# A 64-sequence decoder stack: one query product per attention, masked copies, norms on another engine, passed waits left out, new engine orders

## What was changed

Each attention makes one query product with the plain weights, and ScalarE writes the two or four copies from that one result, with a column of ones and zeros (`heads8`, `heads16`) as scale, so that the other heads' rows become zero. Queries, keys and values of one attention share one bank; in the first cross-attention ScalarE's query copies come after VectorE's copies of keys and values (`keys_read`). The norms go from GpSimd to VectorE. `wait_once` leaves out a wait for a bank, or for `silu_done` on TensorE, if the same engine has waited for that count or a higher one in the same body. The planner's times, urgencies and split points are new, and so the order of each engine.

```diff
-CELL_W = dict(edge=0, q=1, k=3, v=4, o=5)
+CELL_W = dict(edge=0, q=1, k=2, v=3, o=4)
...
-for _name, _n in (("ident", 128), ("tri", 128), ("onehot", 32), ("minus", 2), ("iota", 8), ("heads8", 2), ("neg_head", 4), ("sum9", 9), ("fill", P)):
+for _name, _n in (("ident", 128), ("tri", 128), ("onehot", 32), ("minus", 2), ("iota", 8), ("heads8", 2), ("heads16", 4), ("neg_head", 4), ("sum9", 9), ("fill", P)):
...
-        if what.cell is not None:
-            return ("pe", 0, 0.86), ("act", 1.09, 1.05)
-        return {0: (("pe", 0, 1.3), ("act", 0.65, 1.05), ("dve", 0.8, 0.6)),
-                1: (("pe", 0, 1.3), ("act", 1.09, 0.93)), 2: (("pe", 0, 0.86), ("act", 1.09, 1.05))}[what.n]
+        return {0: (("pe", 0, 0.65), ("dve", 0.88, 0.54), ("act", 0.6, 1.3)),
+                1: (("pe", 0, 0.65), ("act", 0.88, 1.8))}.get(what.n, (("pe", 0, 0.65), ("act", 0.88, 1.2)))
...
     if kind == "norm":
-        return ("pool", 0, 0.35),
+        return ("dve", 0, 0.34),
...
-        "ssd": (("pe", 0, 2.4), ("act", 0.86, 1.26), ("dve", 1.74, 1.28)),
+        "ssd": (("pe", 0, 2.38), ("act", 0.9, 1.2), ("dve", 1.72, 1.28)),
...
-        "gate": (("pe", 0, 0.1), ("dve", 0.4, 0.7), ("pool", 0.75, 0.6)),
-        "gates": (("act", 0, 0.23), ("pool", 0.25, 2.2)),
+        "gate": (("pe", 0, 0.1), ("dve", 0.4, 0.64), ("pool", 0.7, 0.36)),
+        "gates": (("act", 0, 0.21), ("pool", 0.25, 2.36)),
         "experts_up": (("pe", 0, 1.75), ("act", 1.09, 1.8), ("pool", 1.9, 2.62), ("dve", 2.75, 1.12)),
-        "experts_down": (("pe", 0, 3.9), ("dve", 1.9, 3.9), ("pool", 3.9, 0.86)),
+        "experts_down": (("pe", 0, 4.0), ("dve", 1.2, 4.8), ("pool", 4.9, 0.86)),
...
-    elif kind == "qkv" and what.heads == 16:
-        yield ("queries", what.n, s)
-        yield (kind, what.n, s)
...
     if kind == "qkv" and what is CROSS0:
-        return (0.0, 1, 1.0), (0.86, 2, 1.0)
-    if kind == "qkv" and what is SELF1:
-        return (0.0, 1, 0.5), (0.86, 1, 1.0)
+        return (0.0, 2, 0.8),
...
-URGENCY = dict(dt=10, gated=-10, scores=20, probs=-10, ssd_out=-5, lin1=-10, experts_down=-20)
+URGENCY = dict(ssd_out=-40, conv=-20, lin2=5, turn_x=20, conv_silu=-20, lin1=-10, turn_o=40, causal_p=-10, mask=40, project=20, norm=5)
...
-SPLIT = [INDEX[at] for at in (("qkv", CELLS[2]), ("qkv", CELLS[0]), ("qkv", CROSS1), ("qkv", SELF1))]
+SPLIT = [INDEX[at] for at in (("qkv", CELLS[5]), ("qkv", CELLS[4]), ("qkv", CELLS[1]), ("own_out", None))]
...
+        keys_read = [sem(f"keys_read{s}") for s in slots]
...
+            reached = {}
+
+            def wait_once(eng, signal, n):
+
+                if reached.get(signal.num, 0) < n:
+                    eng.wait_ge(signal, n)
+                    reached[signal.num] = n
+
             def arrived(eng, job):
 
                 b, n = body.turn[job]
-                eng.wait_ge(bank_full[b], n)
+                wait_once(eng, bank_full[b], n)
...
-                    eng.wait_ge(bank_read[b], n)
+                    wait_once(eng, bank_read[b], n)
...
-                        pe.wait_ge(bank_read[b], n - 1)
+                        wait_once(pe, bank_read[b], n - 1)
...
-                    pe.wait_ge(silu_done, body.silu[("conv_silu", 0, s)] + 1)
+                    wait_once(pe, silu_done, body.silu[("conv_silu", 0, s)] + 1)
...
                             else:
                                 wait_read(pe, ("project", n - 1, s))
                             wq, wk, wv = (cell_w[:, CELL_W[name], a.cell, :] for name in "qkv")
-                            wq = [cell_w[:, CELL_W["q"] + m, a.cell, :] for m in range(2)]
...
-                            wq = [w(f"q{n}")[:, m * P:(m + 1) * P] for m in range(a.per_group)]
-                            wk, wv = w(f"k{n}"), w(f"v{n}")
-                        if a.heads == 16:
-                            b = claim(("queries", n, s))
-                            for m in range(4):
-                                ins = mm(b[:, m * TOK:(m + 1) * TOK], wq[m], source)
-                            filled(ins, ("queries", n, s))
-                            b, o = claim((kind, n, s)), 0
-                        else:
-                            b, o = claim((kind, n, s)), 2 * P
-                            for m in range(2):
-                                mm(b[:, m * TOK:(m + 1) * TOK], wq[m], source)
-                        mm(b[:, o:o + a.keys], wk, src_k)
-                        filled(mm(b[0:a.keys, o + P:o + P + DM], src_v, wv), (kind, n, s))
+                            wq, wk, wv = w(f"q{n}"), w(f"k{n}"), w(f"v{n}")
+                        b = claim((kind, n, s))
+                        mm(b[:, 0:TOK], wq, source)
+                        mm(b[:, P:P + a.keys], wk, src_k)
+                        filled(mm(b[0:a.keys, 2 * P:2 * P + DM], src_v, wv), (kind, n, s))
...
-                        if a.heads == 16:
-                            wait_read(pe, ("queries", n, s))
...
-                    elif kind == "qkv" and what is CROSS0:
-                        b = arrived(act, ("queries", what.n, s))
-                        for m in range(4):
-                            ins = act.activation(queries_T(s, what)[:, m, :], b[:, m * TOK:(m + 1) * TOK], ACT.Identity,
-                                                 bias=col("bq0", m))
-                        read_out(ins, ("queries", what.n, s))
                     elif kind == "qkv":
+
                         a, job = what, (kind, what.n, s)
-                        if a is SELF1:
-                            b = arrived(act, ("queries", a.n, s))
-                            read_out(act.activation(queries_T(s, a), b[:].rearrange("p (m t) -> p m t", m=4), ACT.Copy),
-                                     ("queries", a.n, s))
-                            b, o = arrived(act, job), 0
-                            act.activation(keys_T(s), b[:, 0:TOK], ACT.Copy)
+                        b = arrived(act, job)
+                        if a is CROSS0:
+                            act.wait_ge(keys_read[s], 1)
+                        for m in range(a.per_group):
+                            bias = (0.0 if a is SELF1 else cell_bias[:, m, a.cell:a.cell + 1] if a.cell is not None else
+                                    col(f"bq{a.n}", m))
+                            ins = act.activation(queries_T(s, a)[:, m, :], b[:, 0:TOK], ACT.Identity, bias=bias,
+                                                 scale=const(f"heads{a.heads}")[:, m:m + 1])
+                        if a is CROSS0:
+                            read_out(ins, job)
                         else:
-                            b, o = arrived(act, job), 2 * P
-                            for i, dst in enumerate((queries_T(s, a)[:, 0, :], queries_T(s, a)[:, 1, :], keys_T(s))):
-                                n = TOK if i < 2 else a.keys
-                                bias = (cell_bias[:, i, a.cell:a.cell + 1] if a is not CROSS1 else
-                                        col("bq2", i) if i < 2 else col("bk2"))
-                                act.activation(dst[:, 0:n], b[:, i * TOK:i * TOK + n], ACT.Identity, bias=bias)
-                        read_out(act.activation(values(s, a)[0:a.keys, :, 0:a.dh],
-                                                b[0:a.keys, o + P:o + 2 * P].rearrange("p (h c) -> p h c", h=a.heads),
-                                                ACT.Copy), job)
+                            keys_bias = (0.0 if a is SELF1 else cell_bias[:, 2, a.cell:a.cell + 1] if a.cell is not None else
+                                         col(f"bk{a.n}"))
+                            act.activation(keys_T(s)[:, 0:a.keys], b[:, P:P + a.keys], ACT.Identity, bias=keys_bias)
+                            read_out(act.activation(values(s, a)[0:a.keys, :, 0:a.dh],
+                                                    b[0:a.keys, 2 * P:3 * P].rearrange("p (h c) -> p h c", h=a.heads),
+                                                    ACT.Copy), job)
...
-                    if kind == "norm":
-                        dst = {"x4": x_4[s], "xa": x_a[s], "x6": y[:, s, :]}.get(what, x_N[:, s, :])
-                        pool.wait_ge(rstd_ready[s], body.stats_count(s, what))
-                        pool.tensor_scalar(dst, y[:, s, :], mv[:, s, 0:1], rstd[:, s, 1:2], ALU.subtract,
-                                           ALU.mult).then_inc(x_norm[s], 1)
-                    elif kind == "mask":
+                    if kind == "mask":
...
-            dve.memset(cell_w[:, 1:3], 0.0)
...
+
+                def normalise(name, s, dst):
+                    dve.wait_ge(rstd_ready[s], body.stats_count(s, name))
+                    dve.tensor_scalar(dst, y[:, s, :], mv[:, s, 0:1], rstd[:, s, 1:2], ALU.subtract,
+                                      ALU.mult).then_inc(x_norm[s], 1)
...
+                    elif kind == "norm":
+                        dst = {"x4": x_4[s], "xa": x_a[s], "x6": y[:, s, :]}.get(what, x_N[:, s, :])
```

(37 more changed lines are left out.)

## The computation

```
x = ln(x + mamba_mixer(x))                       # conv, SSD, gate, out-projection
x = ln(x + xattn0(x, ctx, mask))                 # 16 heads of 8
x = ln(x + moe(x))                               # 8 experts, top 2
x = ln(x + attn1(x))                             # 16 heads of 8, causal after the softmax
x = ln(x + xattn1(x, ctx))                       # diagonal self part, 8 heads of 16, feed-forward
x = ln(x + cells(x))                             # 6 chained cells, each an attention of 8 heads of 16

# every attention:
q, k, v = x @ Wq + bq, src_k @ Wk + bk, src_v @ Wv + bv
score[h] = q[:, h] @ k[:, h].T / sqrt(dh)        # h: the dh columns of one head
out[:, h] = softmax(score[h]) @ v[:, h]
out = out @ Wo
```

## Baseline

| | |
|---|---|
| time, median of 3 runs | 7106.34 us (7104.47 to 7122.68) |
| the profiled execution | 7120.76 us, its span 7119.0 us |
| instructions | 193365 |
| mean granted TensorE clock | 0.927 of full speed |
| DMA | 44.71 MB, mean 6 GB/s |

### Profiler output for the unedited kernel

How to read it: one execution, slowest core, us unless ns; L and a number is a source line. 1 busy time by engine, 2 the same in 40 slices (tenths; PEclk the granted TensorE clock), 3 DMA queues, 4 the chain that set the end, 5 groups by cost and what they waited for, 6 DMA issues and landing times. The chain is left out here.

```text
span 7119.0 us, 193365 instructions
## 1 busy us (share of the span) xinstructions
PE 6111.4 (86%) x74851; PEld 4985.6 (70%) x74851; DVE 4400.2 (62%) x15011; ACT 4291.3 (60%) x12545; POOL 3805.2 (53%) x5065
## 2 busy tenths in 40 slices
PE   5888888888888888898888988889888888888887
PEld 4776777767777777677776777767777777777776
DVE  6558476574755747567475664747658476574753
ACT  4457475665756657566574655747566475665754
POOL 4546546364563645646456464654746546364561
PEclk8899999999999999899998999999899999999998
DMA  2000000000000000000000000000000000000000
GB/s 82 2 6 4 5 4 2 7 3 6 4 2 7 3 6 4 5 4 3 6 4 5 5 2 6 4 5 5 2 6 4 5 4 2 7 3 6 4 2 3
DMA packets 57330, 44.71 MB, mean 6 GB/s; under 512 B 30328, under 2 KB 55296, under 8 KB 55680
## 3 DMA queue, kind: packets, MB, share of 16 engines
q1 hardware_dynamic: 56320, 31.22, 1.6%
HBM read 27.00 MB, written 4.19 MB: 4 GB/s over the span
## 5 line engine op out<-in xcount | busy, mean ns | idle before, releaser
L821 PE MATMUL bank<-big 32*128 32x128 f32 (+6 forms) x20006 | 1509.6, 346 | 250.5 <-DVE big L1565 80.7
L1565 DVE SCALAR_TENSOR_TENSOR big<-bank,cols,big 128x127 f32<-128x127 f32 (+2 forms) x6144 | 1618.0, 345 | 52.1 <-ACT big L1187 52.0
L1642 DVE TENSOR_REDUCE top_score<-bank 128x2 f32<-128x256 f32 (+3 forms) x2304 | 939.6, 471 | 912.3 <-PE bank L821 909.4
L821 PEld LDWEIGHTS bank<-big 32*128 32x128 f32 (+3 forms) x20006 | 985.6, 194 | 540.3 <-issue 267.5
L1394 POOL TENSOR_TENSOR tanh_v<-tanh_v,big 128x512 f32<-128x512 f32 x768 | 987.7, 1286 | 559.2 <-ACT tanh_v L1198 444.3
L1395 POOL TENSOR_TENSOR big<-tanh_v,big 128x512 f32<-128x512 f32 x768 | 975.7, 1270 | 60.2
L1348 POOL TENSOR_SCALAR rstd<-mv 128x1 f32<-128x1 f32 x640 | 152.9, 239 | 1559.6 <-DVE mv L1517 1433.0
L1187 ACT ACTIVATE big<-bank,cols 128x128 f32<-128x128 f32 x2048 | 771.3, 468 | 260.6 <-PE bank L821 259.4
L1280 ACT ACTIVATE big<-bank 128x256 f32<-128x256 f32 (+2 forms) x2048 | 674.8, 417 | 349.2 <-PE bank L821 349.0
L821 PE MATMUL bank<-big,cell_w 128*128 128x128 f32 x3840 | 647.1, 304 | 104.9 <-issue 67.5
L821 PE MATMUL bank<-x_in_T,in_w 128*128 128x128 f32 x4608 | 695.5, 298 | 45.3 <-DVE big L1565 15.8
(11 more groups left out here) (177 smaller groups left out, 10946.4 us busy)
## 6 DMA issues: line engine op xcount, KB each, us to landing
x_in_T<-in_x_T SPq DMA_DIRECT2D x64, 64.0 KB, 3.0
big<-in_prep SPq DMA_DIRECT2D x1, 4096.0 KB
x_N<-in_x SPq DMA_DIRECT2D x64, 64.0 KB, 1.9
out_x<-y SPq DMA_DIRECT2D x64, 64.0 KB, 1.6
ctx_T<-in_ctx_T SPq DMA_DIRECT2D x64, 60.0 KB, 2.3
in_w<-in_w_in SPq DMA_DIRECT2D x1, 2320.0 KB
up_w<-in_up SPq DMA_DIRECT2D x1, 2048.0 KB
misc_w<-in_misc SPq DMA_DIRECT2D x1, 1860.0 KB
```

The costliest lines, as they stand in the source:

```text
L821: return pe.matmul(o, lhsT, rhs, start=start, stop=stop, skip_group_check=True)
L1565: ins = dve.scalar_tensor_tensor(out=v[:, t, back:], in0=b[:, t * P:(t + 1) * P - back], scalar=col("taps", TAPS * ch + TAPS - 1 - back), ...
L1642: read_out(dve.tensor_reduce(tops(s, a, j), b, AX, ALU.max), job)
```

## Measured

The edit saved 3.1% of the run time.

The changed kernel takes 6888.4 us (6876.57 to 6909.02, four runs) against 7105.59 us before: ratio 0.9692, 95% interval 0.9664 to 0.972, about 217 us less. The profiled execution took 6886.33 us, its span 6884.7 us against 7119.0 us.

A forecast was written before the change was run, and what follows sets the result against it. The prediction took TensorE to bound the steady loop. It summed 7106 - 280 (products) - 60 (norms) + 70 (new waits) = 6836 us, given as 6840 us, range 6710 to 6990.

The forecast's parts named there:

- 280 us less for the products: Query products of all attentions: 1664 fewer TensorE records at 0.168 us busy time each, 280 us less.
- 60 us less for the norms: Transposes waiting for norms: a quarter of TensorE's 217.5 + 26.7 us idle time taken back, 60 us.
- 70 us given back by VectorE and ScalarE: New waits from added VectorE and ScalarE work and from first cross-attention query copies following VectorE's key copy: 70 us.
- the new orders may win or lose, and I put both at zero: Replanned engine orders and skipped waits: no row prices the waits, orders may go either way; each counted as zero.
- TensorE's removed work would mostly come off the end: Steady loop: TensorE, busy 6111 of 7119 us, idles in many short waits, so time removed there mostly shortens the kernel.
- 0.35 us estimated: Norms moved to VectorE: about 0.35 us each against 814 ns on GpSimd; 512 add 179 us to VectorE.
- 56 us counted: Query copies on ScalarE: one 599 ns eviction becomes four of 369 ns, 64 x 0.88 = 56 us added.

## Review

### Why the prediction came out right, and which of its steps were wrong

The prediction gave 6840 us, in a range of 6710 to 6990 us, as a sum: 280 us less for the products, 60 us less for the norms, 70 us given back by VectorE and ScalarE, nothing for waits and orders. Measured were 6888.4 us. The range and the direction hold. That the sum came within 50 us was luck: its terms are not worth what it says, and they do not add up.

**The main cause.** The gain of about 217 us is a joint one, of cheaper pieces (one product, norms on VectorE) and an order planned for them. In the profiled executions 190.5 of the 234.3 us are time that TensorE is no longer busy. The four corners show that it takes both, as ratios to the kernel before; old and new planner tables are the urgencies, split points and item times, and the planner's times for products and norms go with the pieces:

| | old planner tables | new planner tables |
|---|---|---|
| old pieces | 1 | 1.0214 |
| new pieces | 1.0179 | 0.9692 |

Either step alone makes the kernel slower, by 2.1% and 1.8%; together they make it 3.1% faster. A loop trip went from 436.3 to 420.5 us. The step of the prediction that failed is "the new orders may win or lose, and I put both at zero", and with it the idea that terms can be added: taken back one at a time from the changed kernel, the products cost 134 us, the norms (in a held order) 260 us and the old tables 346 us, together more than three times the gain. One part was never changed by itself: in the two attentions of 16 heads the queries now share a PSUM bank with the keys and values.

**The products.** That TensorE's removed work would mostly come off the end holds in the new order: with the products issued again and nothing else changed the kernel took 134 us longer. In the old order it fails: with the products cut there, only 18 us came off. In that kernel's profiled execution, the longest of ten, TensorE was busy only 71.8 us less and idle 75.6 us more, and its mean clock fell from 0.927 to 0.909: 1293 us of the span at the lower level in place of 1046 us. Those 247 us at half speed can hold back up to 124 us of work, an estimate that about fills the gap between the 71.8 us and the 193.6 us that these records are worth by the next paragraph. In one trip the gain was paid back by stretches at the lower clock level, in which the same 32 matmul records took 5.87 us in place of 3.84 us, so that the trip reached the same point at the same 423.64 us. The Trainium skill's page "TensorE: Matmul & The Clock Gate", section "What's actually happening", says that "the default state is throttled, and activity releases the throttle". This stretch agrees in direction, with 5.92 us busy of 8.00 before the fall and a clock of 0.57 after it; but a stretch of the kernel before with 5.96 us busy of 8.00 kept its clock of 1.00, and what set the two apart was not found.

The size was off too. The 280 us came from 0.168 us a record, a mean over all records of the group that uses the cell weights. The two groups that hold the products lost 105.6 us and, 300.8 less 212.8, 88.0 us: 193.6 us for 1664 records, 0.116 us each. Issued again, they added 208.9 us to these groups, 0.126 us each. The removed products followed one another in a run; that this is why they cost less than the mean is likely, but was not isolated.

**The norms.** The prediction gave them 60 us, a quarter of TensorE's 244 us of waits ahead of the transposes. In the changed kernel these waits fell by 146.5 us. With the norms back on GpSimd in the same order they were 165.4 us longer, TensorE's records were busy 111.8 us longer at a lower clock, and the kernel took 260 us more. With the norms on VectorE in the old order the kernel gained nothing (ratio 1.0008), and the waits fell only to 208.1 us. How much of the 260 us belongs to the norm and how much to an order that was made without it on GpSimd was not separated.

**The charge.** The 70 us for more work on VectorE and ScalarE cannot be read off as one number. VectorE's norms took 0.46 us on average (235.9 us for 512), against 0.35 us estimated: 432 of them took 0.34 us on average, and 80 took 1.10 us, beside GpSimd. ScalarE was busy 147.8 us longer, against 56 us counted: the sum left out that the mask is one more column operand, with which the query copies that also add a bias take 458 to 471 ns. But with the mask left out the kernel gained only 19 us, which is not clear of noise. TensorE's waits for ScalarE's copy of the values out of PSUM did rise from 32.8 to 129.3 us.

**The skipped waits**, put at zero, are worth about 19 us, if anything: with every wait issued again the kernel took 19 us longer, and the intervals with and without them overlap.

### What to carry to other kernels

Where a fixed order of many pieces runs on several engines, price a change of pieces and a new order together: here either alone cost 2%, both gained 3.1%. Before counting on time taken off the busiest engine, look at what it will wait for next, and at the granted clock: where TensorE had more idle time here, the rest of its work ran slower too. Size removed matmuls by what such matmuls add in a run, not by a group's mean (0.116 to 0.126 us here against 0.168 us).

### What the runs showed of the hardware that was not expected

Each column operand of a ScalarE instruction costs: the query copies of 128x128 out of PSUM took 288 ns with neither scale nor bias column, 369 to 383 ns with one and 458 to 471 ns with two. Without the scale column the three kinds of them went from 374 to 288, from 458 to 369 and from 471 to 383 ns. The Trainium skill's page "ScalarE: Activation LUTs", section "What ACT_TABLE_LOAD costs", says that each such pointer operand adds about 93 ns. The runs agree, with 86 to 89 ns for the scale column.

A norm on VectorE took 344 ns as a rule and up to 1285 ns beside GpSimd. All 80 norms of the changed kernel that took over 0.7 us ended 80 to 87 ns after a GpSimd TENSOR_TENSOR that had begun before them. One of them in the timeline (start us, us):

```profile
711.74 1.26 POOL L1375 TENSOR_TENSOR tanh_v<-tanh_v,big 128x512 f32<-128x512 f32 x1
711.81 1.27 DVE L1494 TENSOR_SCALAR x_N<-y,mv,rstd 128x128 f32<-128x128 f32 x1
```

The Trainium skill's page "SBUF — State Buffer", section "SBUF: two separate sides", calls the port pair that the two engines share "an exclusive lock, not a bandwidth split". These lines agree with that, as the norm began 0.07 us after GpSimd's instruction and lasted until just past its end. Whether the norm is one of the VectorE instructions that take this pair, no run here isolates; and two norms that began beside a GpSimd TENSOR_SCALAR of 0.56 us were not held (341 and 345 ns).
